# A macaron block with routed experts and windowed attention: tile turns first in their slots, gate turns one batch ahead, skewed weights of two heads interleaved

**Profile.** The page is one execution under the profiler, slowest core; times in us unless marked ns, Lnnn a source line. Parts: engine busy times, 40 slices in busy tenths (PEclk is TensorE's granted clock), DMA queues, the critical chain, the costliest instruction groups (busy, mean ns, idle before and its releaser), DMA issues.

```text
span 1465.3 us, 24044 instructions
## 1 busy us (share of the span) xinstructions
PE 1037.4 (71%) x9172; PEld 546.0 (37%) x9173; DVE 1074.0 (73%) x1574; ACT 1109.1 (76%) x556; POOL 1075.4 (73%) x329
## 2 busy tenths in 40 slices
PE   6149924666768777876877787788787878519885
PEld 5148821112224323322422332333232235318775
DVE  4425566778897998889789798888979888504745
ACT  3025526999999999989998999999999997114543
POOL 2544416999899899978989998997898894513353
PEclk9999967999999999999989999998999999659998
DMA  8111160000453138047133604814541384793133
GB/s 277 41 50 55 54 240 29 0 0 1 116 80 94 61 79 151 1 116 116 59 100 55 135 1 116 128 47 116 73 101 59 72 159 130 167 122 102 42 102 105
DMA packets 131512, 130.09 MB, mean 89 GB/s; under 512 B 74537, under 2 KB 110802, under 8 KB 130386
## 3 DMA queue, kind: packets, MB, share of 16 engines
q1 hardware_dynamic: 125394, 118.12, 35.4%
q0 software_dynamic: 4864, 10.00, 2.4%
q10 hardware_dynamic: 1152, 0.53, 0.1%
HBM read 72.18 MB, written 56.44 MB: 88 GB/s over the span
## 4 chain that ended last, share of the span: by engine, by line
POOL 46%; ACT 15%; PE 14%; issue 11%; DVE 8%; DMA 3%; DVEq 2%; POOLq 0%; SPq 0%; ACTq 0%
POOL A L574 41%; ACT A L650 7%; ACT A L656 6%; PE CT L1236 6%; POOL sorted_tokens L548 4%; PE ACC L1251 2%; DVEq L332 2%; PE CT L1210 1%; DVE A L983 1%; PE ACC L1288 1%; DMA sorted_tokens<-LT,A 1%; DVE A L938 1%; PE MX L1358 1%; DVE X L954 1%; DMA A<-sorted_tokens 1%
## 5 line engine op out<-in xcount | busy, mean ns | idle before, releaser
L574 POOL TENSOR_TENSOR A<-DPAD 128x4092 f32<-128x4092 f32 (+5 forms) x96 | 691.9, 7228 | 70.4 <-PE ACC L1288 69.6
L1288 PE MATMUL ACC<-A,WSEL 128*32 128x512 f32 (+15 forms) x4032 | 501.0, 612 | 187.7 <-ACT A L650 154.6
L983 DVE SCALAR_TENSOR_TENSOR A<-SPAD,PCOL,CT 128x1022 f32<-128x1022 f32 (+15 forms) x504 | 597.0, 1246 | 49.2 <-PE ACC L1288 49.0
L650 ACT ACTIVATE A<-A,BDMG 128x3072 f32<-128x3072 f32 (+15 forms) x128 | 456.2, 3564 | 10.4 <-POOL A L574 9.8
L656 ACT ACTIVATE A<-A 128x3072 f32<-128x3072 f32 (+15 forms) x128 | 444.5, 3473 | 22.9 <-DVE A L983 22.9
L1288 PEld LDWEIGHTS ACC<-A,WSEL 128*32 128x32 f32 x4032 | 113.6, 111 | 463.1 <-issue 216.8
L574 POOL TENSOR_TENSOR A<-DPAD,DNOW 128x3072 f32<-128x3072 f32 (+3 forms) x32 | 218.4, 6824 | 48.0 <-DVE DPAD L967 40.9
L557 POOL DMA_INDIRECT expert_outputs<-A x88 | 86.3, 981 | 170.0 <-DVE A L947 165.1
L623 ACT ACTIVATE A<-A 128x512 f32<-128x512 f32 x88 | 55.4, 629 | 136.5 <-DVE A L930 136.5
L930 DVE TENSOR_TENSOR A<-CT,COLS 128x512 f32<-128x512 f32 x88 | 60.8, 691 | 83.5 <-PE CT L1236 82.6
L548 POOL DMA_INDIRECT sorted_tokens<-LT,A x64 | 62.4, 975 | 53.8 <-issue 39.0
(11 more groups left out here) (188 smaller groups left out, 1175.8 us busy)
## 6 DMA issues: line engine op xcount, KB each, us to landing
R<-band SPq DMA_DIRECT2D x32, 1024.0 KB, 7.5
exponentials<-LT SPq DMA_DIRECT2D x8, 2080.0 KB, 6.3
R<-exponentials SPq DMA_DIRECT2D x8, 2048.0 KB, 12.7
band<-R SPq DMA_DIRECT2D x120, 128.0 KB, 7.0
sorted_tokens<-R SPq DMA_DIRECT2D x2, 3096.0 KB, 11.2
A<-sorted_tokens SPq DMA_DIRECT2D x80, 64.5 KB, 1.9
LT<-expert_outputs SPq DMA_DIRECT2D x8, 512.0 KB, 5.5
band<-V SPq DMA_DIRECT2D x1, 4096.0 KB, 20.0
```

The lines of the kernel that those rows point to most:

```text
L574: pool.tensor_tensor(DQ[m % 2][:, 0:n, lo:T], one, other, ALU.subtract).then_inc(diff_d, 1)
L650: act.activation(quad, quad, ACT.Gelu, bias=BDMG[:, :], scale=-1.0 if negated(m) else 1.0).then_inc(gelu_d, 1)
L983: last = dve.scalar_tensor_tensor(BQ[m % 2][:, i, lo:T], SPAD[:, PAD - back:PAD - back + T - lo], PCOL[:, HORIZON - 1 - j:HORIZON - j], SP ...
L1288: last = pe.matmul(sums[32 * q:32 * q + 32, cols], WSEL[:, kind, k, :], src, start=(k == 0), stop=(k == 3), tile_position=(0, 32 * q), ski ...
```

**Old kernel.**

| what | value |
|---|---|
| median of 3 runs | 1468.05 us (1464.57 to 1469.28) |
| the profiled execution | 1467.28 us, span 1465.3 us |
| TensorE, VectorE, ScalarE, GpSimd busy | 71%, 73%, 76%, 73% |
| the chain that ended last, by engine | GpSimd 46%, ScalarE 15%, TensorE 14%, issue 11%, VectorE 8% |
| DMA packets | 131512, of them 74537 under 512 B |
| mean granted clock of TensorE | 0.933 |

**Reference program.**

```python
x = x + 0.5 * ffn(layernorm(x))
x = x + attn(layernorm(x))
x = x + 0.5 * ffn(layernorm(x))

# ffn: 8 experts (128 -> 512 -> 128), the best one of each token
xn = x * rsqrt(mean(x * x) + 1e-6) * rms_w
scores = softmax(xn @ gate_w.T)
e = argmax(scores)
out = (silu(xn @ W1[e] + b1[e]) @ W2[e] + b2[e]) * max(scores)

# attn: 16 heads, window of 64 keys, 16 numbers of displacement a head
strain = disp_win - disp                      # each key of the window less the query
bond = gelu(strain @ W_strain + rel_emb @ W_pos) @ W_bond
damage = sigmoid(gelu(strain @ W_dmg + b_dmg) @ W_dmg_out + b_dmg_out)
weights = softmax(where(cmask, bond - 10 * damage, -inf))
out = einsum(weights, val_win) @ W_cproj
```

**Change tried.** In `expert`, TensorE turns tile `c + 2` ahead of the up products of `c + 1`, and VectorE scales it ahead of the bias addition of `c + 1`. In the gate of the first part, the turn of batch `b` is issued ahead of the gate products of batch `b - 1`. The first unit's projections follow the turn of the second batch, not the third, and VectorE waits for ScalarE's normalised tokens ahead of the units. Two heads' skewed weights alternate element by element, in the tiles and in `band`, so that one contiguous piece of a band write is 2 x 64 elements, not 64; the numerators read their moving operand with a stride of two elements.

```diff
 def wt_slot(v, n):
-    return YT[:, ...].rearrange("p (h j) -> p h j", h=HH) \
+    return YT[:, ...].rearrange("p (g j k) -> p g j k", g=HH // 2, k=2) \
         if v == UNITS - 1 and n >= 4 else WT[n % 4]

 # bands(): one write
-                     ap=[[HH * BANDW + 1, KEYS], [BANDW, HH], [1, HORIZON]])
-        queue.dma_start(to, wt_slot(v, n)[z * KEYS:(z + 1) * KEYS, :, :]
+                     ap=[[HH * BANDW + 2, KEYS], [2 * BANDW, HH // 2], [1, 2 * HORIZON]])
+        queue.dma_start(to, wt_slot(v, n)[z * KEYS:(z + 1) * KEYS, :, :, :].rearrange("p g j k -> p g (j k)")

 # VectorE, expert()
+    if inside(ph, i, c + 2):
+        k = (c + 2) % 2
+        later(x_turned, dve, ph, i, c + 2, 0)
+        later(up_done, dve, ph, i, c + 2, 2)
+        dve.tensor_scalar(XST[k], XT[ph][k], COLS[:, E:E + 1], None, ALU.mult).then_inc(xt_ready, 1)
     if inside(ph, i, c + 1):
...
-    if inside(ph, i, c + 2):
-        k = (c + 2) % 2
-        later(x_turned, dve, ph, i, c + 2, 0)
-        later(up_done, dve, ph, i, c + 2, 2)
-        dve.tensor_scalar(XST[k], XT[ph][k], COLS[:, E:E + 1], None, ALU.mult).then_inc(xt_ready, 1)

 # VectorE, task()
-    dve.tensor_copy(wt_slot(v, blk), MX[blk % 2][:, :].rearrange("p (j h) -> p h j", h=HH)
+    dve.tensor_copy(wt_slot(v, blk), MX[blk % 2][:, :].rearrange("p (j g k) -> p g j k", g=HH // 2, k=2)

 # VectorE, ahead of the units
     for half in range(2):
         copy_damage(0, 0, half)
+    dve.wait_ge(act_scaled, B + len(NORMS[1]))

 # TensorE, expert()
+    if inside(ph, i, c + 2):
+        k = (c + 2) % 2
+        pe.wait_ge(x_arrived[(c + 2) % UNROLL], ...)
+        later(xt_ready, pe, ph, i, c + 2, 2)
+        pe.transpose(XT[ph][k], XS[(c + 2) % UNROLL][:, 0:D], IDENT[:, :]).then_inc(x_turned, 1)
     if inside(ph, i, c + 1):
...
-    if inside(ph, i, c + 2):
-        k = (c + 2) % 2
-        pe.wait_ge(x_arrived[(c + 2) % UNROLL], ...)
-        later(xt_ready, pe, ph, i, c + 2, 2)
-        pe.transpose(XT[ph][k], XS[(c + 2) % UNROLL][:, 0:D], IDENT[:, :]).then_inc(x_turned, 1)

 # TensorE, gate of the first part
-    for b in range(B):
-        gate(0, b)
+    turn(0, 0)
+    for b in range(1, B):
+        if b >= 2:
+            pe.wait_ge(u_evacuated, b - 1)
+        turn(0, b)
+        gate_matmuls(0, b - 1, 0)
+    gate_matmuls(0, B - 1, 0)

 # TensorE, numerators(): the moving operand of a strip
-                     bands[keys, i, 4 * r + q, first:first + width],
+                     bands[keys, i, 2 * r + q // 2, first:first + width, q % 2],

 # TensorE, the turns ahead of the units
     turn(1, b)
-    if b == 2:
+    if b == 1:
+        pe.wait_ge(yt_ready, 1)
         for half in range(2):
             damage_half(0, 0, 0, half)
         bond(0, 0, 0)
```

More of the change, by code:

```diff
@@ L92, in prog @@
         WT = [R[:, GROUPS * T + i * HH * HORIZON:GROUPS * T + (i + 1) * HH * HORIZON].rearrange(
-            "p (h j) -> p h j", h=HH) for i in range(4)]
+            "p (g j k) -> p g j k", g=HH // 2, k=2) for i in range(4)]
         BWAT = GROUPS * T + 4 * HH * HORIZON
@@ L96, in prog @@
             "p (i c) -> p i c", i=2) for i in range(2)]
-        BW = [bw.rearrange("p i (h c) -> p i h c", h=HH) for bw in BWF]
+        BW = [bw.rearrange("p i (g c k) -> p i g c k", g=HH // 2, k=2) for bw in BWF]
         LTS_BW = [R[:, i * 2 * HH * BANDW:(i + 1) * 2 * HH * BANDW].rearrange("p (i c) -> p i c", i=2)
@@ L339, in wt_slot @@
         def wt_slot(v, n):
-            return YT[:, (n - 4) * BANK:(n - 3) * BANK].rearrange("p (h j) -> p h j", h=HH) \
+            return YT[:, (n - 4) * BANK:(n - 3) * BANK].rearrange("p (g j k) -> p g j k", g=HH // 2, k=2) \
                 if v == UNITS - 1 and n >= 4 else WT[n % 4]
@@ L933, in expert @@
                                       ALU.add).then_inc(biased, 1)
-                if inside(ph, i, c + 2):
-                    k = (c + 2) % 2
-                    later(x_turned, dve, ph, i, c + 2, 0)
-                    later(up_done, dve, ph, i, c + 2, 2)
-                    dve.tensor_scalar(XST[k], XT[ph][k], COLS[:, E:E + 1], None, ALU.mult).then_inc(xt_ready, 1)
-                    if c < UNROLL or ph > 0:
-                        expert_of(dve, ph, i, c + 2, held)
+                if inside(ph, i, c + 2) and (c < UNROLL or ph > 0):
+                    expert_of(dve, ph, i, c + 2, held)
                 if inside(ph, i, c):
@@ L1212, in gate_matmuls @@
                 last.then_inc(gate_logits, 1)
[L1214 to L1219, removed]
             def ranks(g):
@@ L1229, in expert @@
             def expert(ph, i, c, held):
+                if inside(ph, i, c + 2):
+                    k = (c + 2) % 2
+                    pe.wait_ge(x_arrived[(c + 2) % UNROLL],
+                               16 * ((SORTED[0] // UNROLL) * ph + i + (c + 2) // UNROLL + 1))
+                    later(xt_ready, pe, ph, i, c + 2, 2)
+                    pe.transpose(XT[ph][k], XS[(c + 2) % UNROLL][:, 0:D], IDENT[:, :]).then_inc(x_turned, 1)
                 if inside(ph, i, c + 1):
@@ L1238, in expert @@
                     last.then_inc(up_done, 1)
-                if inside(ph, i, c + 2):
-                    k = (c + 2) % 2
-                    pe.wait_ge(x_arrived[(c + 2) % UNROLL],
-                               16 * ((SORTED[0] // UNROLL) * ph + i + (c + 2) // UNROLL + 1))
-                    later(xt_ready, pe, ph, i, c + 2, 2)
-                    pe.transpose(XT[ph][k], XS[(c + 2) % UNROLL][:, 0:D], IDENT[:, :]).then_inc(x_turned, 1)
                 if inside(ph, i, c):
@@ L1352, in numerators @@
                 pe.wait_ge(bw_loaded[c % 2], 16 * (2 * v + c // 2 + 1))
-                bands = LTS_BW[c - 2].rearrange("p i (h c) -> p i h c", h=HH) if v == UNITS - 1 and c >= 2 else \
+                bands = LTS_BW[c - 2].rearrange("p i (g c k) -> p i g c k", g=HH // 2, k=2) if v == UNITS - 1 and c >= 2 else \
                     BW[c % 2]
```

**Predicted.** The prediction put four places on the path to the end, with GpSimd pacing the attention units and TensorE's weight loads the new slots: 1468 - 4.5 - 4.5 - 9 - 12 = 1438 us, range 1424 to 1453.

**Effect.** New time over old: 0.9715, so faster.

The changed kernel took 1424.95 us as the median of four runs (1422.15 to 1433.39), beside 1468.63 us for the kernel before (four runs as well): a ratio of 0.9715 with a 95% interval of 0.9691 to 0.9739, or 43.7 us less. The profiled execution spans 1423.5 us, against 1465.3 us.

A forecast was written before the change was run, and what follows sets the result against it.

The forecast's parts named there:

- slot term: Expert slots: with the scaling first, TensorE's weight loads set the pace, 2.2 us a slot from 2.33; about 9 us less.
- count of slots: Expert slots of both feed-forward parts: some 75 undisturbed slots were to gain, about 9 us in all.
- band term: Before the second feed-forward part: 512 B packets halve their number, writes end some 8 us earlier; about 12 us less.
- gate term: Gate stage: next turn issued ahead, copies run under products, three waits of 1.5 us go; about 4.5 us less.
- start of attention: Attention start: VectorE's 4.88 us wait for the first projection goes, GpSimd starts some 4.5 us sooner and the shift lasts.
- named way to slower: Numerators in the units: stride-two operand doubles each strip, pair 11 overruns GpSimd's period by some 5 us; about 1480 us.

**Why the prediction was right, and two of its terms were not.**

**The main cause is the order of VectorE's work in an expert slot.** Before, a tile's scaling stood behind the bias addition of another tile, which waits for TensorE's up products; the next up products wait for the scaling. That loop took 2.33 us a slot. The new slot order alone, on both engines, took 25.7 us off (1467.21 to 1441.47 us), of 43.7 us for the whole change. VectorE's half alone took off 18.7 us; TensorE's half alone nothing (1467.30 us). The prediction named this loop and what would pace a slot in its place, TensorE's weight loads. That was right: from one tile's weight loads to the next tile's the changed kernel takes 1.93 us in the slot read, and TensorE no longer waits for the scaling.

**The slot term was mis-sized: 9 us against 25.7 us.** The prediction added the spans of the groups, 0.97 + 0.97 + 0.14 us, plus gaps, and came to 2.2 us a slot. Spans of consecutive groups overlap in the trace: a group of eight loads starts about 0.9 us before the next one. The time of a slot came to about 1.9 us, three times the saving per slot that was forecast (0.4 and not 0.13 us). Starts have to be subtracted, not durations added. The gap behind the turn, which was counted as lasting, mostly goes with TensorE's half of the order: 7 us between the run with both halves and the run with VectorE's alone.

The count of slots was too high, which hid part of this. The prediction had 75 of the 88 slots gain; in the second part 21 of the 47 intervals between stores kept their time (72.0 us before, 70.6 us with the slot order alone), since other work of TensorE and the routing of the last batch fill them. The first slots gained otherwise: from its first up products to its first store the first part took 8.0 us before and 5.6 us after, and TensorE's weight loads went from 0.22 to 0.12 us each 9.2 us behind those products before and 3.0 us after.

**The band term was mis-sized: 12 us against about 3 us.** The prediction said that half as many packets of twice the size, if each cost little more, would end the band writes some 8 us earlier, and counted on 12 us for the scatter's landing and the first tile's load. The 16.41 us that it read as the time of eight writes are only their issue; the 16 writes of the last unit took 30.4 us in that trace. Each packet took 1.4 times as long (83.9 ns and not 60.8 ns), so a third of the writes' DMA time went and not nearly half. The band reads, issued earlier, moved into the time of the writes and of the scatter's landing; the writing lasted about 3 us less, and not 8. How much of the shortfall is the reads' and how much the packets' is not shown. With the interleaved layout alone the kernel took 1463.84 us against 1467.21 us, an interval that reaches no change, and the last scatter still landed 13.75 us after its issue. That landing varies by several us between traces (11.75 to 15.60 us), so of the 4.5 us that the traces before and after show between the first scatter and the first store of the second part, not all need be the layout's.

**The gate term held in time, with a wait miscounted.** The prediction took three waits of 1.51 us away; four go, and with the gate's order alone the logits came 5.9 us earlier and the kernel took 4.3 us less (forecast 4.5). In the trace of the whole change the logits came 8.9 us earlier; the other 3.0 us are a stretch at twice the pace on TensorE, which the prediction did not have.

**The start of attention held.** VectorE's wait of 4.88 us for the first unit's projections went, GpSimd paced the units as before, and the shift reached the end: with these projections put back behind the third batch's turn, the changed kernel took 1429.07 us and not 1424.95 us, 4.1 us more (forecast 4.5).

**The named way to slower did not come.** The numerators' products, whose moving operand now has a stride of two elements and which might have taken twice as long, have a median of 272 ns, against 269 ns before; the stretch from GpSimd's first difference to the first scatter of the second part took 1024.2 us, against 1024.6 us.

So the forecast of 1438 us, with 1424.95 us measured, missed by 13 us, with one term 17 us too small and another 9 us too large. That the time still lies in the range of 1424 to 1453 us, 1 us from its end, is in part luck. The single effects add up to 25.7 + 4.3 + 3.4 + 4.1 = 37.5 us. Of the 6 us to 43.7 us, 3.0 are seen at the gate, as the stretch at doubled pace; the rest is within the spread of these runs and wasn't taken apart.

**What to carry to other kernels.**

In a software pipeline, order each engine's queue so that what another engine waits for comes ahead of what itself waits for that engine. An operation that depends on nothing recent can still sit on the critical loop because of what stands before it in its queue; moving it cost nothing here. Take the pace of back-to-back groups from the differences of their starts, and don't count on larger DMA packets where the engines are full: ask what a packet costs at each size, and what else will use the time that is freed.

**What the hardware showed that was not expected.**

TensorE's clock rose late, and at different times, in programs that differ little. In the kernel before, a weight load takes 1.76 / 8 = 0.22 us through the whole gate and still in the first slots, and 0.12 us in the slots from 101.3 us on. The trace's record of the granted clock begins at that point, at 101.28 us with 1.00 (2.4 GHz), and holds nothing earlier; the views give 1.00 for a stretch without a record, so that the start of this kernel looks like full speed and is not. The pace of the loads shows it.

In the changed kernel the record begins at 11.16 us with 1.00, after TensorE had been busy without a pause from 7.5 us. It falls to 0.50 (1.2 GHz) at 14.57 us, while TensorE is still busy, and rises again at 86.25 us, in the first slots. The loads take 0.12 us from about 11 to 15 us and 0.22 us from there to about 86 us: pace and record agree wherever there is a record. With the gate's order alone TensorE was just as busy from 7.4 us on, and yet stayed at 0.22 us until its record begins, at 94.47 us. Why one execution gets the early stretch and another does not stays open.

The mean clock is about 0.90 in three of four executions of the whole change, in three of four with the first unit's projections put back, and in four of ten with the gate's order alone; in all recorded executions of kernels with the old gate order it is 0.92 to 0.94. A lower mean doesn't stand for a slower TensorE here. The changed kernel's record has 71.68 us at 0.50 behind the early stretch; half of that, over a span of 1423.5 us, is 0.025, about the whole difference, and the kernel before ran the same stretch at the same pace without a record of it. The one other execution of the first two had 0.930 and 0.924 and was the longest of its four, 1433.39 and 1441.12 us, which is more than the 3 us of the early stretch; no trace of these two is kept, and the cause stays open. With the gate's order alone the two kinds differ by 1.3 us (means of 1461.6 us at the lower mean clock and 1462.9 us).
